# TensorE's address registers loaded by group instead of by batch, in two stages of a graph network kernel

**Profile.** The page is one execution under the profiler, slowest core; times in us unless marked ns, Lnnn a source line. Parts: engine busy times, 40 slices in busy tenths (PEclk is TensorE's granted clock), DMA queues, the critical chain, the costliest instruction groups (busy, mean ns, idle before and its releaser), DMA issues. The chain is left out here.

```text
span 7851.7 us, 100048 instructions
## 1 busy us (share of the span) xinstructions
PE 4020.5 (51%) x23996; PEld 3500.7 (45%) x24004; DVE 3722.1 (47%) x8553; ACT 1083.0 (14%) x2345; POOL 4731.9 (60%) x4988
## 2 busy tenths in 40 slices
PE   1045936666676776666666433334333335555554
PEld 0023625555565665466665333333333332554553
DVE  8999766666676666533343222222222222332333
ACT  2000002222244333111111000000000001111111
POOL 4777767777700000377776577774777773776772
PEclk6555556666697999666666766667666665777776
DMA  2200003333462110222322323224223222223222
GB/s 82 68 2 2 2 18 106 106 106 106 103 222 71 3 3 3 100 52 52 51 52 47 107 52 52 52 52 101 53 52 51 52 52 43 59 59 51 59 59 26
DMA packets 571542, 469.59 MB, mean 60 GB/s; under 512 B 454983, under 2 KB 471453, under 8 KB 571481
## 3 DMA queue, kind: packets, MB, share of 16 engines
q0 software_dynamic: 158192, 275.72, 16.4%
q1 hardware_dynamic: 404361, 140.32, 7.5%
q10 hardware_dynamic: 8928, 52.83, 1.7%
HBM read 351.86 MB, written 116.52 MB: 60 GB/s over the span
## 5 line engine op out<-in xcount | busy, mean ns | idle before, releaser
L1889 POOL DMA_INDIRECT Y_rows<-scratch_Y,rows x2496 | 2372.4, 951 | 1946.6 <-DMA scratch_Y<-Y_window 1177.2
L2010 PE MATMUL acc<-onehot,Y_rows 128*128 128x128 f32 x3328 | 676.2, 393 | 932.4 <-DMA Y_rows<-scratch_Y,rows 932.4
L2010 PEld LDWEIGHTS acc<-onehot,Y_rows 128*128 128x128 f32 x3328 | 650.7, 303 | 950.7 <-issue 950.7
L2112 POOL DMA_INDIRECT T_rows<-scratch_T,rows x832 | 790.2, 950 | 355.2 <-issue 341.8
L1942 DVE TENSOR_SCALAR onehot<-col,loc,edge_weight 128x128 f32<-128x128 f32 x2496 | 669.8, 367 | 639.7 <-PE acc L2010 639.6
L1269 POOL DMA_INDIRECT Q_rows<-scratch_Q,rows x806 | 764.6, 949 | 267.3 <-issue 223.2
L860 POOL DMA_INDIRECT scratch_rec<-scatter_recs,scatter_rows x782 | 771.7, 987 | 250.4 <-issue 231.4
L1421 PE MATMUL psum_h<-PN,onehotT 128*128 x1612 | 520.8, 464 | 408.3 <-ACT attr_termsT L1376 212.3
L2010 PE MATMUL acc<-Y_rows,onehot 128*128 128x128 f32 x1664 | 337.8, 393 | 720.6 <-DMA Y_rows<-scratch_Y,rows 720.6
L2010 PEld LDWEIGHTS acc<-Y_rows,onehot 128*128 128x128 f32 x1664 | 324.9, 303 | 733.4 <-issue 733.4
L1421 PEld LDWEIGHTS psum_h<-PN,onehotT 128*128 128x128 f32 x1612 | 422.2, 321 | 472.5 <-issue 435.9
(11 more groups left out here) (419 smaller groups left out, 6812.1 us busy)
## 6 DMA issues: line engine op xcount, KB each, us to landing
scratch_c<-c_gamma ACTq DMA_DIRECT2D x62, 832.0 KB
c_in<-scratch_c SPq DMA_DIRECT2D x62, 832.0 KB, 4.4
Y_rows<-scratch_Y,rows POOLq DMA_INDIRECT x2496
scratch_Y<-Y_window SPq DMA_DIRECT2D x75, 512.0 KB, 2.6
slots<-scratch_rec SPq DMA_DIRECT2D x1638, 2.0 KB
attr<-scratch_rec SPq DMA_DIRECT2D x832, 8.0 KB
T_rows<-scratch_T,rows POOLq DMA_INDIRECT x832
Q_rows<-scratch_Q,rows POOLq DMA_INDIRECT x806
```

The source lines that it names most:

```text
L1889: nc.gpsimd.indirect_dma_start(rows[:, h, u, :], None, table, bass.IndirectOffsetOnAxis(ap=idx[:, h, u:u + 1], axis=0))\
L2010: added = nc.tensor.matmul(ps[:, ds(win[u], P)], stay, move, start=False, stop=True, skip_group_check=True)
L2112: nc.gpsimd.indirect_dma_start(rows[:, h, u, :], None, table, bass.IndirectOffsetOnAxis(ap=idx[:, h, u:u + 1], axis=0))\
```

**Old kernel.**

| what | value |
|---|---|
| time, median of 3 runs | 7857.86 us (7849.27 to 7870.01) |
| profiled execution: its own time / span | 7853.39 / 7851.7 us |
| PE busy | 4020.5 us (51%) |
| DVE busy | 3722.1 us (47%) |
| ACT busy | 1083.0 us (14%) |
| POOL busy | 4731.9 us (60%) |
| layer 0's second pass, first to last matmul | 2193.4 to 2418.6 us |
| layer 1, first to last accumulating matmul | 2512.6 to 3111.8 us |

**Task.**

```python
# layer 0: messages of the edges, summed by source node
h = ef @ W1 + b1
h = (h - mu) * rsqrt(var + BN_EPS) * gamma + beta
msgs = relu(h) @ W2 + b2
sums = segment_sum(msgs, row, num_segments=n_nodes)
# layer 1: normalised adjacency times the transformed nodes
h = x @ W.T
msg = h[src] * norm[:, None]
agg = segment_sum(msg, dst, num_segments=N) + b
```

**Patch.** Both stages load the registers just ahead of each group: in layer 1 eight (4 source, 4 destination) ahead of each group of four pairs, in layer 0's second pass 4, 3, 3 and 3 ahead of the groups (0,4), (4,7), (7,10), (10,13) of a batch. The list of pairs is laid out in SBUF by group instead of by batch, and a memset of the table that the wide load read past its filled places is gone.

```diff
@@ stage_setup
-            nc.gpsimd.memset(K["tab0"][:, :], 0)
@@ helpers
-def body_offsets(eng, tab, row, i, top):
+def some_offsets(eng, row, at, n, top):
     Memory.made += 1
-    regs = [eng.alloc_register(name=f"tile_{Memory.made}_{u}") for u in range(2 * BP)]
-    eng.load(regs, tab[row:row + 1, ds(i * (2 * BP), 2 * BP)])
-    values = [eng.snap(r, donate=True, min_val=0, max_val=top) for r in regs]
-    return values[0:B], values[BP:BP + B]
-
-
-def pair_offsets(eng, pairs, i):
-
-    Memory.made += 1
-    regs = [eng.alloc_register(name=f"pair_{Memory.made}_{u}") for u in range(2 * BB)]
-    eng.load(regs, pairs[0:1, ds(i * (2 * BB), 2 * BB)])
-    values = [eng.snap(r, donate=True, min_val=0, max_val=(NW - 1) * P) for r in regs]
-    return values[0:BB], values[BB:2 * BB]
+    regs = [eng.alloc_register(name=f"some_{Memory.made}_{u}") for u in range(n)]
+    eng.load(regs, row[:, ds(at, n)])
+    return [eng.snap(r, donate=True, min_val=0, max_val=top) for r in regs]
@@ stage_edge_sum, TensorE
-                if h == 0:
-                    wins = body_offsets(pe, K["tab0"], 1, i, (NW - 1) * P)
-                win = wins[h]
-                need(pe, S["onehot_made"], b + 1)
-                need(pe, S["rest_made"], b + 1)
-                need(pe, S["messages_made"], b + 1)
-                for u in range(B):
-                    last = nc.tensor.matmul(acc[:, ds(win[u], P)], msg[:, h, u, :], oh[:, h, u, :], start=False,
-                                            stop=True, skip_group_check=True)
+                for g, (s, e) in enumerate(GROUPS):
+                    win = some_offsets(pe, K["tab0"][1:2, :], b * BP + s, e - s, (NW - 1) * P)
+                    if g == 0:
+                        need(pe, S["onehot_made"], b + 1)
+                        need(pe, S["rest_made"], b + 1)
+                        need(pe, S["messages_made"], b + 1)
+                    for u in range(s, e):
+                        last = nc.tensor.matmul(acc[:, ds(win[u - s], P)], msg[:, h, u, :], oh[:, h, u, :], start=False,
+                                                stop=True, skip_group_check=True)
@@ stage_nodes0, the list of pairs
-            by_batch = K["pairs"][:, :].rearrange("o (b r t) -> o b r t", r=2, t=BB)
+            by_group = K["pairs"][:, :].rearrange("o (g r t) -> o g r t", r=2, t=GB)
             for r in range(2):
-                sp.dma_start(by_batch[:, :, r, :], d["pairs"][r:r + 1, :].rearrange("o (b t) -> o b t", t=BB))\
+                sp.dma_start(by_group[:, :, r, :], d["pairs"][r:r + 1, :].rearrange("o (g t) -> o g t", t=GB))\
@@ stage_gcn, TensorE
-                src, dst = pair_offsets(pe, pairs, b)
                 for g in range(groups):
+                    place = some_offsets(pe, pairs, (b * groups + g) * (2 * GB), 2 * GB, (NW - 1) * P)
+                    src, dst = place[0:GB], place[GB:2 * GB]
                     need(pe, S["blocks_back"], groups * b + g + 1)
...
-                        k = g * GB + u
-                        last = nc.tensor.matmul(acc[:, ds(dst[k], P)], blocks[:, g % 2, u * P:(u + 1) * P], H[:, ds(src[k], F)],
+                        last = nc.tensor.matmul(acc[:, ds(dst[u], P)], blocks[:, g % 2, u * P:(u + 1) * P], H[:, ds(src[u], F)],
```

More of the change, by code:

```diff
@@ L1517, in _ @@
             clear_acc(nc, K, acc)
-            wins = None
             def batch(b, h, i):
-                nonlocal wins
-                if h == 0:
-                    wins = body_offsets(pe, K["tab0"], 1, i, (NW - 1) * P)
-                win = wins[h]
-                need(pe, S["onehot_made"], b + 1)
-                need(pe, S["rest_made"], b + 1)
-                need(pe, S["messages_made"], b + 1)
-                for u in range(B):
-                    last = nc.tensor.matmul(acc[:, ds(win[u], P)], msg[:, h, u, :], oh[:, h, u, :], start=False,
-                                            stop=True, skip_group_check=True)
+                for g, (s, e) in enumerate(GROUPS):
[7 more added lines that the diff above has]
+                                                stop=True, skip_group_check=True)
                 last.then_inc(S["summed"].sem, 1)
```

**Estimate beforehand.** TensorE's sequencer, stopped by register loads, was taken to limit both stages. Layer 1's +19 us and the second pass's +40 us made +59, or +64 with half of the uncertain small costs: 7922 us, range 7875 to 7980.

**After the run.** Slower: a run takes 0.82% more time than it did.

| | before | after |
|---|---|---|
| median | 7862.10 us (4 runs, 7849.27 to 7870.01) | 7925.72 us (4 runs, 7923.22 to 7927.88) |
| ratio after / before | | 1.0082, 95% interval 1.0065 to 1.0100 |
| span of the profiled execution | 7851.7 us | 7924.2 us |
| layer 0's second pass, first to last matmul | 225.2 us | 333.5 us |
| layer 1, first accumulating matmul to VectorE's copy of the sums | 599.6 us | 556.2 us |

The change made the kernel 64 us slower. The forecast, 7922 us, lay 60 us above the median before in this table (64 above the 7857.86 us known when it was made). The two stages did not move as forecast, though: the pass became 108 us slower, and layer 1 became 43 us faster.

What follows compares the result with a forecast made beforehand.

Steps and rivals of the forecast that it cites:

- both of its terms: Layer 1 +19 us over 88 batches and layer 0's second pass +40 us over 31 bodies, adding up to +59 us.
- The limit: Layer 1 and layer 0's second pass: TensorE's sequencer, not its array, limits both; a load of address registers stops it.
- the price of a load: Both stages: some 400 ns a load and 54 ns a register; splitting a load repeats the 400 ns.
- the sequencer's other work: Second pass, besides loads: 1.5 us of tiles and some 0.3 us of address computation and waits a batch.
- the strongest way to the other side: Small loads far cheaper, 550 ns for 8 and 300 for 3: about 7765 us; chance of a faster kernel 0.08.
- line of the prediction: Register loads, from 13 (1103 ns) and 32 (2132 ns): 832 ns for 8, 616 for 4, 562 for 3.
- The first and third terms of the sum: Layer 1, each group: 0.71 us from group start to the load, and 0.16 us from load end to next group.
- The other side of the comparison: Layer 1 before the change: a batch takes 6.59 us, against 6.81 us forecast for after.
- The rate of 0.117: Second pass: the sequencer prepares 13 tiles in 1.4 us, 0.117 us a tile; the array needs 0.23.
- the lump of 0.3 us a batch: Second pass: some 0.3 us of address computation and waits a batch, beside tiles and loads.

**Why the total was right and both of its terms were wrong.**

The prediction said 7922 us, and the kernel took 7925.7, slower by 64 us. That it came so near was luck: two errors of 62 and 68 us cancelled. It forecast layer 1 19 us slower, and it became 43 us faster; it forecast layer 0's second pass 40 us slower, and it became 108 us slower. With only layer 1 changed the kernel took 43.2 us less than before, with only the pass changed 106.7 us more.

**The main cause of the slower kernel** is the price of loading 3 registers at a time in layer 0's second pass. There the one load of 32 registers a body (2138 ns) became eight loads a body, six of them of 3 registers at 776 ns each, the other two at 340 ns: 5.34 us of the sequencer's time a body instead of 2.14. The array then waited for the sequencer ahead of nearly every group, and the pass grew from 225.2 to 333.5 us. With the same number of loads, each of 4 registers from a place that is a multiple of four (332 ns each, tiles grouped 4, 4, 4, 1), the pass took 253.7 us and the kernel 7826.3 us, ratio 0.9973 (0.9964 to 0.9983) to before. So 80 of the 108 us went with the slow loads. The other 28 us stay with eight quick loads a body: the pass is not helped by the splitting even then, and the kernel is faster than before only by what layer 1 gained.

**The limit was named rightly.** The prediction took the sequencer, which loads registers, computes addresses and issues the matmuls, as the limit of both stages. After the change ScalarE and VectorE wait for TensorE in the pass (214.0 and 132.3 us, before 108.4 and 29.0), and the array's 241 idle times (88.0 us) all end 0.15 to 0.49 us behind the end of a load. Before the change the profile puts the array's waits in the pass to ScalarE, but 30 of them (32.9 us) end 0.45 to 0.50 us behind the end of the load of 32. In layer 1 before the change, a load of 2.13 us starts at 2804.5 while the array still works; the array has nothing to do from 2805.14, and starts again after 1.66 us, 0.16 us behind the load's end. By the Trainium skill ("Advanced Engine Details and Errata", section "Sequencer Loop"), a sequencer pushes an engine's instructions into a queue and executes control instructions itself; the trace agrees.

**The step that failed is the price of a load**, and in the pass also the size of the sequencer's other work (below). The prediction drew a line through the two sizes of load that the trace of before had, 1103 ns for 13 registers and 2132 for 32: 400 ns a load and 54 a register. As the strongest way to the other side it named small loads far below that line (550 ns for 8, 300 for 3). That came near for 8 registers and was wrong for 3. Measured:

| registers | start in the row | ns | line of the prediction |
|---|---|---|---|
| 4 | multiple of 4 | 332 to 341 | 616 |
| 8 | multiple of 4 | 592 | 832 |
| 32 | multiple of 4 | 2132 | 2132 |
| 13 | multiple of 4 | 1103 | 1103 |
| 3 | 4, 7, 10 | 774 to 784 | 562 |
| 4 | 7, 10 | 1007 to 1012 | 616 |

The first three rows lie on a line of their own: (592 - 335) / 4 = 64 ns a register, (2132 - 592) / 24 = 64, and 335 - 4 x 64 = 79 ns a load. The last two differ by 231 ns for one register. The 13 is 79 + 12 x 64 = 847 ns and 256 for the thirteenth, 192 more than a quick one. Drawn out along the line from 13 to 32 registers, these 192 ns become 192 x 32 / 19 = 323 of the 400 ns that seemed to be the fixed price of a load; the fixed price that fits the quick loads is five times smaller. That is why splitting is cheap in layer 1 and dear in the pass.

**Layer 1.** A group was to take 0.71 us of issuing, 0.83 of load and 0.16 until the next start, 1.70 together. With 0.59 for the load the same sum gives 1.46 us, 5.85 a batch. The trace has 531.3 us for 88 batches, 6.04 a batch, against 599.2 / 88 = 6.81 before. The first and third terms of the sum held but for 0.05 us a group, the load was too dear by 240 ns four times a batch: 0.96 x 88 = 84 us. The other side of the comparison was off as well. The prediction took 6.59 us for a batch before, from one batch in the trace, where the stage's mean is 6.81, the very number that it forecast for after: against the mean, its own sum says no change instead of 19 us.

The gain itself comes from the overlap. The four loads of a batch take 4 x 592 = 2.37 us, more than the one of 2.13, but each now runs while the array works on a group (1.4 to 1.8 us each), and the array's waits for the sequencer in the stage fell from 159.7 us to 38.3.

**Not all of that gain arrived.** The matmuls of layer 1 became 68 us shorter, but the stage only 43. The prediction did not see the next limit: SyncE issues the DMAs of the next layer's records one after another in 557 us, hidden behind 599 us of matmuls before and no longer behind 531. VectorE waits for the last of them ahead of the copy of the sums, 24.9 us behind the last matmul. With 8 of the 64 batches of these DMAs issued one stage earlier, the copy followed the last matmul by 0.4 us and the stage took 531.6 us, and the ratio of the kernel to before fell from 1.0082 to 1.0046.

**The pass.** It was to take 4.1 us a batch and 0.35 a body, 4.3 us a batch, and took 333.5 / 62 = 5.38. Loads are 0.37 us of the difference (2.67 instead of 2.30: three of 776 instead of 562, one of 340 instead of 616). The other 0.7 us is the sequencer's work between loads: between the end of one load of 3 and the start of the next lie 0.52 us in the trace for three tiles, where the prediction's 0.117 us a tile gives 0.35, between the load of 4 and the next 0.95 us for four tiles (0.47), and behind the last load of a batch 0.9 us. Over 62 batches the loads are 23 us of the 68 that the forecast of the pass lacked, and this work 45; so here the mis-sized work between loads is the larger of the two errors. The rate of 0.117 was read from a stretch in which 13 tiles went by without a load or a group's address computation, and the lump of 0.3 us a batch set beside it was too small. Which of the sequencer's instructions make up the rest was not measured.

**What did not matter.** TensorE's granted clock was 0.99 of full speed in the pass, before and after. The remaining difference of the two profiled executions lies ahead of the changed stages: the pass began 5.9 us later in the profile after. No run of the parts shows this as a cost of the change: with the pass alone changed, its first load starts at 2185.6 us, earlier than the 2186.8 before the change.

**What to carry to other kernels.**

Price a sequencer's load of registers from loads of the same count and alignment: pad counts and starts to multiples of four, even if registers stay unused, and only then decide how to split. Quick loads alone do not make splitting pay. In layer 1, where the array waited 160 us in all for the one wide load of each batch, four loads took 68 us off the matmuls; in the pass, where the one wide load of a body left the array idle for 33 us in all, eight quick ones still left 36 us and the pass 28 us longer. The two changes together were slower than layer 1's alone (ratio 0.9973 against 0.9947), so each stage is best decided by itself. Compare a stage's forecast with its mean before, not with one batch. And before counting on a stage's gain, look how long every other engine works in that stage: the first one that is longer than the new time takes the rest.

**What the runs showed of the hardware.**

A load of registers from SBUF by TensorE's sequencer has two speeds in these traces. Where the start in the row and the count are multiples of four 32-bit words, a register takes 64 ns on top of 79 ns for the load (4 registers took 332 to 341 ns, 8 took 592, 32 took 2132). Registers outside whole fours that start at a multiple of four take about 231 ns each (3 registers took 776 ns, 4 from places 7 and 10 took 1007 to 1012); of 13 from a multiple of four, the sum 1103 ns fits twelve quick ones and one of 256. Three registers cost more than eight. Four 32-bit words are 128 bits, and the Trainium skill ("Advanced Engine Details and Errata", section "Sequencer Memory") has the sequencer's data memory 128 bits wide; that this is the reason is not shown by any run here. Counts of 1, 2, 5 and 6, and a count of 8 or more from a place that is no multiple of four, stay unmeasured.
